# Leftover rows of a float32 layer as one stacked rounded matmul, with products issued four steps ahead

**Trace summary.** One profiled execution on the slowest core, in us unless ns is written; L12 is line 12 of the kernel. 1 busy time (PEld: TensorE's weight loads), 2 busy tenths in 40 slices (PEclk: granted clock), 3 DMA queues, 4 the chain that ended last, 5 costly groups with the idle time before them and its releaser, 6 DMA issues.

```text
span 964.0 us, 18073 instructions
## 1 busy us (share of the span) xinstructions
PE 909.9 (94%) x3610; PEld 662.6 (69%) x3610; DVE 768.9 (80%) x2358; ACT 640.5 (66%) x2191; POOL 757.0 (79%) x421
## 2 busy tenths in 40 slices
PE   0389999999999999999999999999999999999998
PEld 0167777677777777777677777777777767777674
DVE  4058888889888888898888888888878788888993
ACT  2047677667767776677677767776776767677573
POOL 7658888787888888898988888988876767676671
PEclk9799999999999999999999999999999999999999
DMA  5022221112222111122221111222111111111000
GB/s 190 12 60 55 55 56 44 30 38 52 54 54 54 46 41 40 40 54 54 54 54 43 41 40 41 54 54 54 52 47 32 38 39 52 52 52 52 1 1 0
DMA packets 33574, 45.29 MB, mean 47 GB/s; under 512 B 11057, under 2 KB 13873, under 8 KB 33426
## 3 DMA queue, kind: packets, MB, share of 16 engines
q1 hardware_dynamic: 29458, 42.97, 16.0%
q0 software_dynamic: 4096, 2.11, 1.6%
HBM read 6.43 MB, written 0.00 MB: 7 GB/s over the span
## 4 chain that ended last, share of the span: by engine, by line
PE 84%; DVE 8%; issue 4%; POOL 3%; DVEq 0%; DMA 0%; ACT 0%; POOLq 0%
PE bank L739 22%; PE bank L741 22%; PE bank L740 22%; PE acc L726 14%; DVE acc_v L577 4%; POOL rows L315 3%; DVE z L531 2%; PE bank L688 2%; PE bank L803 1%; DVE sum L259 1%; DVE sum_v L259 0%; DVE sums L642 0%; PE bank L798 0%; PE bank L703 0%; PE bank L782 0%
## 5 line engine op out<-in xcount | busy, mean ns | idle before, releaser
L343 POOL TENSOR_TENSOR acc_p<-acc_p,terms 128x1024 f32<-128x1024 f32 x223 | 549.4, 2463 | 148.2 <-ACT terms L461 144.7
L577 DVE SCALAR_TENSOR_TENSOR acc_v<-bank,scale,acc_v 128x128 f32<-128x128 f32 x1984 | 534.8, 340 | 133.5 <-PE bank L741 133.0
L461 ACT ACTIVATE terms<-bank,scale 128x128 f32<-128x128 f32 x1792 | 488.1, 383 | 205.1 <-PE bank L741 195.7
L739 PE MATMUL bank<-w_hi,cur_hi 128*128 128x512 f32 x1024 | 469.9, 459 | 2.9 <-DVE acc_v L577 2.8
L741 PE MATMUL bank<-w_hi,cur_lo 128*128 128x512 f32 x1024 | 405.8, 396 | 0.0
L740 PE MATMUL bank<-w_lo,cur_hi 128*128 128x512 f32 x1024 | 404.8, 395 | 0.0
L739 PEld LDWEIGHTS bank<-w_hi,cur_hi 128*128 128x128 f32 x1024 | 192.8, 188 | 86.2 <-DVE acc_v L577 38.6
L740 PEld LDWEIGHTS bank<-w_lo,cur_hi 128*128 128x128 f32 x1024 | 193.5, 189 | 75.9 <-issue 37.1
L741 PEld LDWEIGHTS bank<-w_hi,cur_lo 128*128 128x128 f32 x1024 | 192.9, 188 | 46.7
L726 PE MATMUL acc<-z,w 128*128 128x512 f32 x320 | 166.0, 602 | 10.7 <-DVE z L531 6.7
L531 DVE TENSOR_TENSOR z<-rolled,x_rep 128x512 f32<-128x512 f32 (+1 forms) x155 | 137.4, 887 | 3.1 <-DMA rolled<-x_rep 1.2
(11 more groups left out here) (60 smaller groups left out, 213.1 us busy)
## 6 DMA issues: line engine op xcount, KB each, us to landing
rolled<-x_rep SPq DMA_DIRECT2D x496, 64.0 KB, 2.0
rolled<-x_rep SPq DMA_DIRECT2D x31, 192.0 KB
w<-in_w SPq DMA_DIRECT2D x1, 2048.0 KB, 8.5
rows<-in_tbl,ids_sb POOLq DMA_INDIRECT x64, 2.5
w_top_sb<-in_w_top SPq DMA_DIRECT2D x2, 512.0 KB, 8.9
next_rows<-in_tbl,next_ids POOLq DMA_INDIRECT x64, 2.6
w<-in_w_forth SPq DMA_DIRECT2D x1, 320.0 KB, 3.3
w_back<-in_w_back SPq DMA_DIRECT2D x1, 320.0 KB, 3.6
```

Source lines behind the costliest of these rows:

```text
L343: nc.gpsimd.tensor_tensor(acc4_p[:, par], acc4_p[:, par], terms[:, place], ALU.add).then_inc(s_added_p, 1)
L461: last = nc.scalar.activation(dest[:, c, hh], bank[:, N2 * hh:N2 * (hh + 1)], ACT.Copy, scale=scale[:, par, h, d:d + 1])
L577: nc.vector.scalar_tensor_tensor(out=total, in0=src, scalar=x_h, in1=total, op0=ALU.mult, op1=ALU.add).then_inc(s_added_v, 1)
L739: nc.tensor.matmul(bank[:], hi, w2_hi[:, g], start=True, stop=False)
```

**Starting point.**

| what | value |
|---|---|
| median of 3 runs | 966.96 us (966.08 to 968.65) |
| the profiled execution | 965.86 us, span 964.0 us |
| PE busy | 909.9 us, 94% |
| VectorE (DVE) busy | 768.9 us, 80% |
| ScalarE (ACT) busy | 640.5 us, 66% |
| GpSimd (POOL) busy | 757.0 us, 79% |
| PE's share of the chain that ended last | 84% (DVE 8%) |
| L739, L740, L741 mixing matmuls | 1024 each, records of 459, 395 and 396 ns |
| L726 layer-1 matmuls | 320 records (two a matmul), 602 ns each |

**Task.**

```python
# e: (512, 32, 32) rows of 32 tables; f0: (1024, 128); f1: (4096, 128)
z = einsum('bhd,bmd->bhmd', e, e).reshape(512, 1024, 32)
cur1 = relu(einsum('bpd,pn->bnd', z, f0))                  # layer 1
z = einsum('bhd,bmd->bhmd', e, cur1).reshape(512, 4096, 32)
cur2 = relu(einsum('bpd,pn->bnd', z, f1))                  # layer 2
h = concatenate([sum(cat([cur1, cur2], 1), -1), dense_ctx], 1)
y = relu(relu(h @ W_top1 + b_top1) @ W_top2 + b_top2) @ W_top3
```

**Patch.** The fifth layer-1 matmul becomes a rounded one. Its 16 leftover products stand three times on 96 partitions (and 16 other rows of each group of 32 have zero weights). ScalarE rounds all of them into `few`, and VectorE overwrites the middle group with the rounding's remainder; the weights, now filled in for three groups, are rounded likewise, with the remainder in the last group. One fp32r matmul of 96 rows then adds high times high, low times high and high times low into `acc1`. It comes last, at place 26 (s = 10), and its product at place 12. The other four products keep their places and their matmuls move two steps later, so that they lie four steps apart. The DMA of its shifted rows is issued first instead of last. At the start, the eight warming matmuls wait until the first 24 gathers of tile 0 have landed, where before they waited until 27 had been issued. Left out below are the declarations of semaphores, the call of `few_lo` at its place, and the wait counts of later gathers.

```diff
@@ -55,11 +55,12 @@
 PER_STEP = HG * ED
 UNITS = G * PER_STEP
 J = 5
+FEW = 3 * F
 EARLY = 11
 LATE_TILES = 5
 GATHER_TILES = 8
 WARM = 8
-NEARLY = 5
+NEARLY = 8
 K1T = 3
 
 
@@ -67,8 +68,10 @@
 STAGE = 5
 X_T = 8
 X_REP = 9
-PRODUCT = [14, 16, 18, 20, 22]
-LAYER1 = [16, 18, 20, 22, 24]
+PRODUCT = [14, 16, 18, 20, 12]
+FEW_HI = 13
+FEW_LO = 16
+LAYER1 = [18, 20, 22, 24, 26]
 CUR1_HI = 27
 CUR1_LO = 28
 SUM1 = 30
@@ -140,6 +143,8 @@
         x_rep = sb("x_rep", [P, COLS])
         rolled = sb("rolled", [P, J, COLS])
         z1 = sb("z1", [P, J, COLS])
+        few = sb("few", [FEW, COLS], F32R)
+        w_few = sb("w_few", [FEW, N1], F32R)
         cur1_hi = sb("cur1_hi", [P, 2, COLS], F32R)
         cur1_lo = sb("cur1_lo", [P, 2, COLS], F32R)
         sum1 = sb("sum1", [P, BLOCKS, COLS])
...
@@ -284,18 +294,17 @@
 
                 again = not isinstance(tile, int)
                 sp.wait_ge(s_x_rep, tile + 1)
+                if again:
+                    sp.wait_ge(s_z_few, tile)
+                sp.dma_start(rolled[0:FEW, J - 1], x_rep[F // 2:F // 2 + FEW]).then_inc(
+                    s_rolled[J - 1], 16)
                 for j in range(J - 1):
                     if again:
-                        sp.wait_ge(s_z1, J * (tile - 1) + j + 1)
+                        sp.wait_ge(s_z1, (J - 1) * (tile - 1) + j + 1)
                     for q in range(Q):
                         k = Q * j + q
                         sp.dma_start(rolled[F * q:F * (q + 1), j], x_rep[k:k + F]).then_inc(
                             s_rolled[j], 16)
-
-                if again:
-                    sp.wait_ge(s_z1, J * tile)
-                sp.dma_start(rolled[0:3 * F, J - 1], x_rep[F // 2:F // 2 + 3 * F]).then_inc(
-                    s_rolled[J - 1], 16)
 
             shift(1)
             with sp.Fori(2, NT) as tile:
@@ -309,13 +318,13 @@
 
         @block.gpsimd
         def _(pool):
-            def gather(dest, of_ids, fields):
+            def gather(dest, of_ids, fields, landed=s_gather):
 
                 for f in fields:
                     nc.gpsimd.indirect_dma_start(
                         out=dest[:, f, :], out_offset=None, in_=tables[f],
                         in_offset=bass.IndirectOffsetOnAxis(ap=of_ids[:, f:f + 1], axis=0),
-                    ).then_inc(s_gather, 16)
+                    ).then_inc(landed, 16)
 
             def spots(fields, n):
 
...
@@ -370,10 +379,10 @@
 
             pool.wait_ge(s_ids, 16)
 
-            gather(rows[:, 0], ids[:, 0], range(F - NEARLY))
-            pool.sem_inc(s_nearly, 1)
+            gather(rows[:, 0], ids[:, 0], range(F - NEARLY), s_nearly)
             gather(rows[:, 0], ids[:, 0], range(F - NEARLY, F))
-            pool.wait_ge(s_gather, 16 * F)
+            pool.wait_ge(s_nearly, 16 * (F - NEARLY))
+            pool.wait_ge(s_gather, 16 * NEARLY)
             pool.sem_inc(s_rows, 1)
             gather(rows[:, 1], ids[:, 1], range(EARLY))
             tile_work(-1, 0)
...
@@ -405,6 +414,8 @@
             for g in range(0, G, 2):
                 nc.scalar.activation(w2_hi[:, g:g + 2], w2[:, g:g + 2], ACT.Copy).then_inc(
                     s_w2_hi, 1)
+            act.wait_ge(s_w1, 1)
+            nc.scalar.activation(w_few[:], w1[0:FEW, J - 1], ACT.Copy).then_inc(s_w_few_hi, 1)
             act.wait_ge(s_dense_in, DENSE_IN)
             nc.scalar.activation(dense_f[:], dense[:], ACT.Copy).then_inc(s_dense_hi, 1)
             nc.scalar.activation(w_dense_f[:], w_dense[:], ACT.Copy).then_inc(s_dense_hi, 1)
@@ -429,10 +440,18 @@
 
                 act.wait_ge(s_x_t, tile + 1)
                 if due(tile - 1):
-                    act.wait_ge(s_z1, J * tile)
+                    act.wait_ge(s_z_few, tile)
+                    act.wait_ge(s_z1, (J - 1) * tile)
                 dest = x_rep if due(tile) else x_first
                 nc.scalar.activation(dest[:], bank_of(par, X_T, "x_t")[:],
                                      ACT.Copy).then_inc(s_x_rep, 1)
+
+            def few_hi(tile):
+
+                act.wait_ge(s_z_few, tile + 1)
+                if due(tile):
+                    act.wait_ge(s_l1, J * tile)
+                nc.scalar.activation(few[:], z1[0:FEW, J - 1], ACT.Copy).then_inc(s_few_hi, 1)
 
             def relu_hi(tile, par):
                 act.wait_ge(s_l1, J * (tile + 1))
@@ -471,6 +490,8 @@
                             copy_scale(tile, its_pair, par)
                         for tile, _, par in layer1_work(pair, p, s, X_REP):
                             copy_x(tile, par)
+                        for tile, _, _ in layer1_work(pair, p, s, FEW_HI):
+                            few_hi(tile)
                         for tile, _, par in layer1_work(pair, p, s, CUR1_HI):
                             relu_hi(tile, par)
                         if live(2 * pair + p) and s % WAYS == 1:
@@ -499,7 +520,6 @@
         def _(dve):
             for part in (sum1, sum2_v, sum2_p):
                 nc.vector.memset(part[:], 0.0).then_inc(s_zeroed, 1)
-            nc.vector.memset(z1[3 * F:, J - 1], 0.0).then_inc(s_zeroed, 1)
             dve.wait_ge(s_w1_in, 32)
             nc.vector.tensor_tensor(w1[:], w1[:], w1_back[:], ALU.add).then_inc(s_w1, 1)
             for n, g in enumerate(range(0, G, 2)):
@@ -515,20 +535,36 @@
             nc.vector.tensor_tensor(w_dense_f[2 * F:], w_dense[2 * F:],
                                     w_dense_f[2 * F:].bitcast(F32), ALU.subtract).then_inc(
                                         s_dense_f, 1)
-            dve.wait_ge(s_zeroed, 4)
+            dve.wait_ge(s_w_few_hi, 1)
+            nc.vector.tensor_tensor(w_few[2 * F:], w1[2 * F:FEW, J - 1],
+                                    w_few[2 * F:].bitcast(F32), ALU.subtract).then_inc(
+                                        s_w_few, 1)
+            dve.wait_ge(s_zeroed, 3)
 
             def product1(tile, j):
 
-                rows = slice(0, P if j < J - 1 else 3 * F)
+                few_rows = j == J - 1
+                rows = slice(0, FEW if few_rows else P)
                 if due(tile):
                     shifted, x = rolled[rows, j], x_rep[rows]
-                    dve.wait_ge(s_rolled[j], 16 * (Q if j < J - 1 else 1) * tile)
-                    dve.wait_ge(s_l1, J * (tile - 1) + j + 1)
+                    dve.wait_ge(s_rolled[j], 16 * (1 if few_rows else Q) * tile)
+                    if few_rows:
+                        dve.wait_ge(s_few, tile)
+                    else:
+                        dve.wait_ge(s_l1, J * (tile - 1) + j + 1)
                 else:
                     shifted, x = banks_rolled[j][rows], x_first[rows]
                     dve.wait_ge(s_x_rep, 1)
                     dve.wait_ge(s_first[j], 1)
-                nc.vector.tensor_tensor(z1[rows, j], shifted, x, ALU.mult).then_inc(s_z1, 1)
+                nc.vector.tensor_tensor(z1[rows, j], shifted, x, ALU.mult).then_inc(
+                    s_z_few if few_rows else s_z1, 1)
+
+            def few_lo(tile):
+
+                dve.wait_ge(s_few_hi, tile + 1)
+                part = few[F:2 * F]
+                nc.vector.tensor_tensor(part, z1[F:2 * F, J - 1], part.bitcast(F32),
+                                        ALU.subtract).then_inc(s_few, 1)
 
             def move_first():
 
...
@@ -656,6 +694,7 @@
         def _(pe):
             pe.wait_ge(s_ident, 16)
             pe.wait_ge(s_w1, 1)
+            pe.wait_ge(s_w_few, 1)
             pe.wait_ge(s_w2_lo, G // 2)
 
             def bank_free(tile, p, s, use):
@@ -706,7 +745,7 @@
 
             def first_layer1():
 
-                pe.wait_ge(s_nearly, 1)
+                pe.wait_ge(s_nearly, 16 * (F - NEARLY))
                 for _ in range(WARM):
                     nc.tensor.matmul(acc1[:], ident[:], w2[:, 0], start=True, stop=True)
                 transposes(-2, 0)
@@ -720,11 +759,16 @@
 
             def layer1(tile, j):
 
-                pe.wait_ge(s_z1, J * tile + j + 1)
+                if j == J - 1:
+                    pe.wait_ge(s_few, tile + 1)
+                    nc.tensor.matmul(acc1[:], w_few[:], few[:], start=False, stop=True).then_inc(
+                        s_l1, 1)
+                    return
+                pe.wait_ge(s_z1, (J - 1) * tile + j + 1)
                 if j == 0 and due(tile):
                     pe.wait_ge(s_sum1, tile)
                 nc.tensor.matmul(acc1[:], w1[:, j], z1[:, j], start=j == 0,
-                                 stop=j == J - 1).then_inc(s_l1, 1)
+                                 stop=False).then_inc(s_l1, 1)
 
             def mix(tile, par, s):
 
@@ -820,7 +864,7 @@
         q, i = divmod(p, F)
         for j in range(J):
             k = Q * j + q if j < J - 1 else F // 2
-            if j == J - 1 and p >= F // 2:
+            if j == J - 1 and (q == 3 or i >= F // 2):
                 continue
             m = (i + k) % F
             forth[p, j] = i * F + m
```

(11 more changed lines are left out.)

**After the run.** Slower: a run takes 3.6% more time than it did.

The changed kernel takes 1002.54 us (median of 4 runs, 999.98 to 1004.83) against 966.99 us before: a ratio of 1.0365, 95% interval 1.0334 to 1.0395. It is 36 us slower.

A forecast was written before the change was run, and what follows sets the result against it. TensorE was taken to bound the kernel where the change acts. 967 - 20 (rounded matmul) - 5 (waits for products) - 1 (start) + 8 (stall from VectorE's crowding) was given as about 948 us, range 938 to 957.

The forecast's parts named there:

- The price of the float32 matmul: Fifth layer-1 matmul on TensorE: 0.87 us in float32 against 0.23 rounded, so 0.64 us off each of 32 tiles.
- the term of 20 us: TensorE's gain from rounding the fifth layer-1 matmul, 0.64 us off each of 32 tiles, 20 us in all.
- The waits for products: TensorE's steady-state waits, 6.7 us from 60 to 910 us: products issued four steps ahead should remove about 5 us.
- The start: First transposes on TensorE: full clock instead of half, as warming now ends close to them, 1 to 2 us saved.
- the price of VectorE's new work: Around the tile boundary: one more VectorE subtraction per tile, about 0.68 us; its lag stalls TensorE, 8 us in all.
- The stall from crowding alone: At the tile boundary: VectorE lags about 0.7 us more, stalling TensorE some 0.3 us per tile, 8 us in all.
- The strongest way to the other side: Crowded VectorE lags beyond what the banks cover; TensorE stalls 0.9 us every tile, 28 us in all, leaving 969 us.

**Why the prediction was wrong.**

The forecast was 948 us, from gains on TensorE and at the start and a small price for VectorE's new work; the kernel took 1002.54 us. The main cause: VectorE's new subtraction stands at the place where the tiles meet, right behind a product. In 13 of 29 tiles that product waits, inside its own record, for a GpSimd add of 1024 columns to end, and it does so in as many without the subtraction. In the other 16 it slips in ahead of the add, and now the subtraction behind it waits for the add instead. VectorE is then late in nearly every tile, and the product four steps later begins behind the start of an add of its own: in 26 of 30 tiles, against 12 of 31 without the subtraction and 1 of 31 before the change. Products rose from 0.89 to 1.15 us in the mean and the subtraction took 1.93 us instead of 0.68, some 81 us of added waiting (41.3 and 39.8). TensorE then waited 51.5 us for banks, where it had waited 1.3. With the subtraction left out the changed kernel took 955.26 us, with it in a looser place of the tile 961.02 us, and in its own place 1002.54 us. With GpSimd's adds cut to 8 columns, the change was 7.2 us faster (949.23 to 942.08 us) instead of 35.6 us slower.

- **The price of the float32 matmul was read rightly, what it brings was not.** It was put at 0.87 us against 0.23 for a rounded one, 20 us over 32 tiles. In the changed kernel's timeline the rounded matmul starts at 510.13 us and the next one at 510.38, 0.25 us. But even with GpSimd's adds cut a tile shrank only from 27.14 to 26.92 us, 0.22 instead of 0.64: as soon as TensorE is faster, VectorE sets part of the tile (15% of the chain instead of 1%). So the term of 20 us brought about 7 where nothing collided.
- **The waits for products went, as forecast.** With the matmuls alone two places later, the kernel before took 958.48 us instead of 966.38. The forecast gave 5 us, the run 7.9, more than the 6.7 us of recorded waits. Short late starts of matmuls may hide inside the modelled ends of the ones before; no run isolates that.
- **The start gave 1 to 2 us, as forecast.** TensorE's granted clock between 48 and 50 us is 1.00 instead of 0.50, and the first remainder of layer 1 starts 1.5 us sooner.
- **The step that failed: the price of VectorE's new work.** VectorE's subtraction was taken as 0.68 us, with 0.3 us of stall of TensorE per tile for the crowding, 8 us in all. It took 1.93 us, and with it at its place the kernel lost 47 us against the same kernel without it. The 0.68 came from an instruction that reads a PSUM bank. The subtraction reads twice from SBUF, as the products do, and these already showed the mark before the change: a mean of 887 ns on the page, against the 0.68 us that single ones take in the timeline, and 1.10 us where one met a GpSimd instruction. The forecast did not ask about that spread. The stall from crowding alone was sized about right: with GpSimd's adds cut it is 0.64 - 0.22 = 0.4 us a tile.
- **The strongest way to the other side had the right end, but not its cause or size.** The forecast had a crowded VectorE lag and TensorE stall 0.9 us a tile, for 969 us, as an unlikely case; it had no wait of VectorE for GpSimd. Measured, a tile grew from 27.67 to 28.81 us although its matmuls should have saved 0.64, so 1.8 us were lost per tile. A lag does not just add up here: a product that begins 0.79 us ahead of an add met none of it, one that begins 0.64 us behind its start took 2.32 us.
- **A slip in the sum.** 967 - 20 - 5 - 1 + 8 is 949, not 948. Nothing hangs on it.

The Trainium skill, on the page SBUF — State Buffer, section "SBUF: two separate sides", calls the pair of ports that VectorE and GpSimd share an exclusive lock that the first comer keeps for its whole instruction; a VectorE instruction with two SBUF inputs is among those that take it. The ends that lie 0.55 us behind the end of the GpSimd add agree with that.

Left open: the adds' cut also frees ScalarE's term buffers sooner, so the exact share of the 35.6 us that is VectorE's waiting is not priced by it. Also open: how much of the remaining 13 us between 961.02 us (subtraction moved, GpSimd's adds whole) and the 948 us that were forecast comes from the product right ahead of the subtraction's first place, which took about 2.7 us in nearly every second tile even without the subtraction, and how much from VectorE's plain lag. No run parts the two.

**What to carry to other kernels.**

Before adding or moving a VectorE instruction with two SBUF inputs, look at when GpSimd works beside it: set the starts of the two engines' instructions side by side in the timeline, and ask whether a lag of half a microsecond puts one behind the other's start. Two such instructions back to back leave no way out: here, in every tile in which the first slipped in ahead of the add, the second met it. A group whose mean is well over the duration of its fastest instruction may be waiting inside its records; here no row of waits said so. Put such extra work where VectorE idles and TensorE's part of the tile is long: here that was worth 41.5 us for one number in the table of places.

**What the runs showed of the hardware.**

- A VectorE `TENSOR_TENSOR` on 512 columns with both inputs in SBUF takes 0.68 us alone. Begun during a GpSimd add of 1024 columns (2.40 us) it ends 0.55 us after the add, so it takes up to 2.77 us. A few that began 0.1 to 0.6 us ahead of the add's record, while GpSimd issued a gather, waited for it too (3.04 to 3.51 us). The 32-partition subtraction takes as long as the 128-partition product in both cases. The wait counts as busy time.
- The add can wait as well. In the kernel before, one that began 0.31 us ahead of the end of a running product took 2.57 us instead of 2.40.
- VectorE's accumulation, a `SCALAR_TENSOR_TENSOR` with one tensor in PSUM and one in SBUF, was not touched: 338 ns in the mean for those that ran wholly beside a large add in the changed kernel, 339 ns for those that met none.
- With GpSimd's adds cut to 8 columns the kernel before was 17 us faster (966.38 to 949.23 us), although GpSimd was in the chain of waits with only 3%.
